# Table stores and the split of pick and gather jobs in a token-table kernel: two tiles in one transfer, 20 and 12 jobs instead of 21 and 11

## The chip, the cores and the metric

The kernel runs on one core of a Trainium2 chip. The metric is the device time of one execution in microseconds (us); lower is better.

## The reference

4096 tokens (32 x 128 integers below 668) go through three layers, and each layer depends on nothing but the token's own embedding:

```
h = token_layer(x)                      # one row of 128 for each of 668 vocabulary entries
h = h + attention(layernorm(h))         # per token: softmax over 16 values of (q - k), times v, a projection, a residual
h = h + ffn(layernorm(h))               # 8 experts 128 -> 512 -> 128, each token by its best expert, weighted
return h                                # [32, 128, 128]
```

The reference's sorting of attention positions is undone before its projection, and nothing is summed over positions. So the output of a token is a function of its id alone.

## The kernel before

The kernel computes a table of all vocabulary rows (668 and one zero row, in 6 tiles of 128 rows) and then gives each of the 4096 tokens its row. The vocabulary rows are sorted by expert (`SORT_ORDER`), go through 13 expert steps (`up`, `gelu`, `down`; TensorE, ScalarE, VectorE), and each finished tile of the sorted table `acc` is announced by the semaphore `tab_done`. The last tile has 29 rows that matter.

The tokens are 32 jobs of 128 tokens, served in two ways:

- Pick jobs (`MM_JOBS`, 21). VectorE writes a one-hot matrix `pick` (table row against token) for every tile, with `is_equal`. TensorE multiplies it with the table, split into three bf16 parts (high, mid, low): three matrix products for each of tiles 0 to 4 and one for tile 5, where the three parts are stacked, so 16 for a job. The jobs go through six banks of PSUM (`MM_PARTS`), one after the other; ScalarE copies each finished bank and stores it from its own DMA queue. Bank 0 is picked while VectorE still writes the `pick` columns of the other banks.
- Gather jobs (`DMA_JOBS`, 11). GpSimd first looks up each token's place in the sorted table (`tok_place`, one indirect DMA for a job, before the table is done). Then the table goes to HBM (`table_rows`), and one indirect DMA for a job gathers the rows. SyncE stores the gathered jobs in the groups of `DMA_PARTS`, each when `rows_got` of its group is full.

The gathers start when `table_out` has counted all six tiles. Tiles 0 to 4 are stored by SyncE, each after its `tab_done`; the first 32 rows of tile 5 by ScalarE, after `tab_done` 6, in `last_high_and_mid`. Between the place lookups and the gathers GpSimd computes the mid and low parts of tiles 0 to 3 (`POOL_TILES`), two instructions a tile. Each engine runs its instructions in the order in which they are written; the waits are semaphores set by hand.

Of the kernel before, what the change touches and what calls it, by code (L numbers as in the profile page):

```python
# [9 lines left out]
F32 = mybir.dt.float32  # L10
# [5 lines left out]
P = 128  # L16
D = 128
# [12 lines left out]
TILES = -(-ROWS // P)  # L30
LAST = ROWS - (TILES - 1) * P
QUARTER = 32
# [7 lines left out]
STEPS = TILES + E - 1  # L40
WIDE = D + 2
JOBS = TOKENS // P
MM_JOBS = 21
DMA_JOBS = JOBS - MM_JOBS
MM_TOKENS = MM_JOBS * P
DMA_TOKENS = DMA_JOBS * P
MM_BANK = 4
MM_PARTS = ((0, 4), (4, 8), (8, 12), (12, 16), (16, 20), (20, 21))
MM_BANKS = len(MM_PARTS)
FIRST_TOKENS = MM_BANK * P  # L50
LAST_OUT = QUARTER

TWO_PI_BELOW = 6.283185
ROUND = 1.5 * 2.0 ** 23
# [31 lines left out]
def build(nc, x_dma, x_mm, phases, vel, vel_scale, consts, token_emb, weights, rows, w1, w2, b2, out):  # L86
    rows_by_expert = nc.dram_tensor("rows_by_expert", [TILES * P, WIDE], F32)
    row_places = nc.dram_tensor("row_places", [P * TILES, 1], U32)
    table_rows = nc.dram_tensor("table_rows", [(TILES - 1) * P + LAST_OUT, D], F32)

# [3 lines left out]
    SORT_EARLY = 2 * P  # L96
    WEIGHED = {5: (0, 2), 6: (2, 4), 7: (4, 6), 8: (6, 8), 9: (8, 10), 10: (10, 11), 11: (11, 12)}
    POOL_TILES = 4
    STAGED = {0: (4, 5), 2: (6, 7, 8), 3: (9, 10, 11)}

    SINE_TILES = ((1, 2, HALF), (2, 4, 0), (4, 6, HALF))
    PAIR_ORDER = (0, 2, 1)
    with ExitStack() as ctx:
        def sb(name, shape, dt=F32):
            return ctx.enter_context(nc.sbuf_tensor(name, shape, dt))

        def sem(name):
            return ctx.enter_context(nc.semaphore(name))
# [90 lines left out]
        acc = sb("acc", [P, TILES, WIDE])  # L199
# [107 lines left out]
        tab_done = sem("tab_done")  # L307
# [29 lines left out]
        table_out = sem("table_out")  # L337
        tok_places = sem("tok_places")

        DMA_PARTS = ((0, 4), (4, 8), (8, 10), (10, DMA_JOBS))  # L340
        rows_got = [sem(f"rows_got{i}") for i in range(len(DMA_PARTS))]
        out_done = sem("out_done")
        ctx.enter_context(nc.allow_low_precision("sums of small whole numbers are exact"))

        def last_rows(t):
            return P if t < TILES - 1 else LAST
# [3 lines left out]
        @block.sync  # L350
        def _(sp):
            sp.dma_start(ph_in[:, :], phases[:, :]).then_inc(phases_in, 16)
            sp.dma_start(rw[:, :], rows[:, :]).then_inc(rw_in, 16)
            sp.dma_start(h[:, 0, :], token_emb[:, :]).then_inc(emb_in, 16)
            sp.dma_start(w[:, :], weights[:, :]).then_inc(w_in, 16)
            sp.dma_start(con[:, :, :], consts[:, :, :]).then_inc(con_in, 16)
            sp.dma_start(vel_gb[:, :, :], vel_scale[:, :, :]).then_inc(scale_in, 16)
            sp.dma_start(tok_in[:, :], x_dma[:, :]).then_inc(tok_loaded, 16)
            sp.dma_start(mm_in[:, :], x_mm.broadcast_to([P, MM_TOKENS])).then_inc(mm_loaded, 16)
            sp.dma_start(w1_sb[:, :, :], w1[:, :, :]).then_inc(w1_in, 16)  # L360
            sp.dma_start(w2_sb[:, :, :, :], w2[:, :, :, :]).then_inc(w2_in, 16)
            sp.dma_start(b2_sb[:, :, :], b2.broadcast_to([P, E, D])).then_inc(b2_in, 16)
            sp.wait_ge(zeros_set, 1)
            sp.dma_start(rows_by_expert.ap()[ROWS:, :], zeros.bitcast(F32)[0:TILES * P - ROWS, 0:WIDE]
                         ).then_inc(tail_zeroed, 16)

            sp.wait_ge(source_cast, 1)
            sp.dma_start(row_places.rearrange("(p t) n -> p (t n)", p=P),
                         source_int[:, :, 0]).then_inc(places_out, 16)

            sp.wait_ge(tail_zeroed, 16)
            sp.wait_ge(rows_sorted, TILES * 16)
            sp.dma_start(acc[:, :, :], rows_by_expert.rearrange("(t p) n -> p t n", p=P)).then_inc(acc_in, 16)

            for t in range(TILES - 1):
                sp.wait_ge(tab_done, t + 1)
                sp.dma_start(table_rows.ap()[t * P:t * P + P, :], acc[:, t, 0:D]).then_inc(table_out, 16)
            for c, (a, b) in enumerate(DMA_PARTS):
                sp.wait_ge(rows_got[c], (b - a) * 16)
                sp.dma_start(out[0:DMA_TOKENS, :].rearrange("(p j) n -> p j n", p=P)[:, a:b, :],  # L380
                             got[:, a:b, :]).then_inc(out_done, 16)
            sp.wait_ge(out_done, 16 * (len(DMA_PARTS) + MM_BANKS))

        @block.gpsimd
        def _(pool):
# [115 lines left out]
            for t in range(TILES):  # L501
                n = last_rows(t)
# [10 lines left out]

            for t in range(POOL_TILES):
                pool.wait_ge(tab_done, t + 1)
# [5 lines left out]
                pool.wait_ge(pool_low_done, t + 1)  # L521

            pool.wait_ge(tok_places, DMA_JOBS * 16)
            pool.wait_ge(table_out, TILES * 16)
            for c, (a, b) in enumerate(DMA_PARTS):
                for j in range(a, b):
                    pool.indirect_dma_start(  # L527
# [4 lines left out]
        def _(act):  # L532
# [96 lines left out]
            def last_high_and_mid():  # L629
                t = TILES - 1  # L630
                act.wait_ge(tab_done, TILES)
                act.dma_start(table_rows.ap()[t * P:t * P + LAST_OUT, :], acc[0:LAST_OUT, t, 0:D]).then_inc(table_out, 16)
                act.activation(last3[0:LAST, :], acc_high[0:LAST, t, :], ACT.Copy).then_inc(high_done, 1)
                act.wait_ge(last_rest_done, 1)
                act.activation(last3[QUARTER:QUARTER + LAST, :], tab_mid[0:LAST, t, :], ACT.Copy).then_inc(mid_done, 1)
# [23 lines left out]
            for c in range(MM_BANKS):  # L659
                a, b = MM_PARTS[c]  # L660
                act.wait_ge(picked, c + 1)
# [7 lines left out]
        def _(pe):  # L669
# [182 lines left out]
            def picking(banks, t, first):  # L852
# [3 lines left out]
                for k in range(1 if last else 3):  # L856
                    if not last:
                        if k == 0:
                            pe.wait_ge(tab_done, t + 1)
                        elif t < POOL_TILES:  # L860
                            pe.wait_ge((pool_rest_done, pool_low_done)[k - 1], t + 1)
                        else:
                            pe.wait_ge((rest_done, low_done)[k - 1], t + 1 - POOL_TILES)
                    else:
# [4 lines left out]
                    for c in banks:  # L869
                        for j in range(*MM_PARTS[c]):  # L870
                            tokens = slice(j * P, (j + 1) * P)
                            i = j - MM_PARTS[c][0]
                            mm = pe.matmul(ps[:, PICK_BANKS[c], i * D:(i + 1) * D],  # L873
# [36 lines left out]
        def _(dve):  # L910
# [256 lines left out]
            def add_bias(b):  # L1167
                dve.wait_ge(down_done, b + 1)
                dve.tensor_tensor(y[:, b, :], ps_y[b % 2],  # L1169
                                  b2_sb[:, one(b, experts[b]), :].rearrange("p a n -> p (a n)"),  # L1170
                                  ALU.add).then_inc(y_read, 1)
# [16 lines left out]
            def rest_and_low(t):  # L1188
# [3 lines left out]
                                  ).then_inc(rest_done, 1)  # L1192
                dve.wait_ge(rest_done, t + 1 - POOL_TILES)
                dve.tensor_tensor(tab_low[:, t, :], tab_rest[:, t, :], tab_mid[:, t, :], ALU.subtract
# [19 lines left out]
            for b in range(STEPS - 1):  # L1214
                add_bias(b)
                for k in STAGED.get(b, ()):
                    experts[k] = expert(k)
# [77 lines left out]
```

## Time and profile before

| | us |
|---|---|
| median of 3 runs (lowest, highest) | 81.8 (81.31, 82.19) |
| the profiled execution, its time | 82.03 |
| its span, first to last instruction | 80.2 |
| TensorE busy | 72.2 (90%) |
| GpSimd busy | 51.8 (65%) |
| VectorE busy | 46.3 (58%) |
| ScalarE busy | 36.3 (45%) |

PE is TensorE's matrix multiplication, PEld its weight load, DVE VectorE, ACT ScalarE, POOL GpSimd, SP SyncE; a "q" behind the name (SPq, ACTq) is the engine's issue of a DMA. Times inside the execution are counted from the span's start. The profiled time is 1.83 us more than its span, and 0.23 us more than the median of the runs. The granted clock of TensorE is at its full level, 2.4 GHz, in all of the span.

### The profile page before, as it was taken

Reading aid. Unit: us, or ns where it says so; the run is one execution under the profiler, and the core shown is the slowest. Engines: PE = TensorE matmul, PEld = TensorE weight load, DVE = VectorE, ACT = ScalarE, POOL = GpSimd, SP = SyncE. Lnnn points to the kernel's source line nnn. Section 1 sums busy time; section 2 is a strip of 40 time slices with the busy share of each in tenths; the row PEclk is TensorE's granted clock in tenths of the full one; section 3 lists DMA queues with packets and bytes.
Section 4 is the critical chain, followed back from the end, with each engine's and each line's share of the span. In section 5 each row is a group of like instructions: output and inputs, shape, how many; then the busy total and the mean of one; then the engine's idle time right before and its main releaser. Section 6 shows DMA issues by size and latency. Waiting matters only on the chain.

```text
span 80.2 us, 2169 instructions
## 1 busy us (share of the span) xinstructions
PE 72.2 (90%) x722; PEld 61.9 (77%) x724; DVE 46.3 (58%) x163; ACT 36.3 (45%) x104; POOL 51.8 (65%) x88
## 2 busy tenths in 40 slices
PE   4999998687998679999999999999999999999940
PEld 1395375356773358989999999999999999999930
DVE  1149976877899798724826795996499800000000
ACT  3986903323335934675266666855532020202040
POOL 7797734960469862867968786878810776867710
PEclk9999999999999999999999999999999999999999
DMA  1879999999610000111104400002210325283755
GB/s 22 216 223 279 326 429 428 426 417 423 251 50 8 0 0 6 33 50 56 35 13 86 114 1 13 1 0 72 59 47 3 131 69 168 65 292 95 229 195 178
DMA packets 5666, 11.04 MB, mean 138 GB/s; under 512 B 1416, under 2 KB 3788, under 8 KB 5272
## 3 DMA queue, kind: packets, MB, share of 16 engines
q1 hardware_dynamic: 3722, 8.37, 29.2%
q10 hardware_dynamic: 990, 1.46, 5.3%
q0 software_dynamic: 944, 1.08, 5.1%
q8 instruction: 6, 0.10, 0.5%
q14 instruction: 4, 0.03, 0.2%
HBM read 8.06 MB, written 2.84 MB: 136 GB/s over the span
## 4 chain that ended last, share of the span: by engine, by line
PE 76%; DVE 14%; ACT 3%; issue 2%; ACTq 0%; DVEq 0%
PE ps L873 23%; PE ps L839 15%; PE ps L848 14%; PE ps L674 6%; PE ps L811 5%; PE ps L710 5%; PE ps L683 4%; DVE sort_pick L1100 2%; DVE stats L951 2%; DVE wide_rows L1007 1%; DVE x L959 1%; ACT attention L662 1%; DVE attention L982 1%; DVE zmax L981 1%; ACT prob L570 1%
## 5 line engine op out<-in xcount | busy, mean ns | idle before, releaser
L626 ACT ACTIVATE act_hid<-ps,w_now 128x128 f32<-128x128 f32 x44 | 12.5, 368 | 7.5 <-PE ps L839 6.9
L527 POOL DMA_INDIRECT attention<-table_rows,tok_place x11 | 11.1, 1005 | 7.0 <-DMA table_rows<-acc 4.0
L848 PE MATMUL ps<-w_sb,act_hid 128*128 (+1 forms) x104 | 13.6, 275 | 0.0
L510 POOL DMA_INDIRECT tok_place<-row_places,tok x11 | 11.0, 998 | 3.4 <-issue 3.4
L848 PEld LDWEIGHTS ps<-w_sb,act_hid 128*128 128x128 f32 x104 | 12.6, 192 | 0.0
L839 PE MATMUL ps<-xT,w_now 128*128 x88 | 11.9, 278 | 0.1
L839 PEld LDWEIGHTS ps<-xT,w_now 128*128 128x128 f32 x88 | 10.7, 192 | 0.4 <-issue 0.3
L674 PE MATMUL ps<-zeros 128*128 128x512 bf16 x26 | 9.8, 485 | 1.2 <-DVE zeros L934 1.2
L873 PE MATMUL ps<-acc,pick 128*128 128x128 bf16 x105 | 10.9, 220 | 0.0
L873 PE MATMUL ps<-tab_rest,pick 128*128 128x128 bf16 x105 | 10.6, 218 | 0.0
L873 PE MATMUL ps<-tab_low,pick 128*128 128x128 bf16 x105 | 10.5, 218 | 0.0
L662 ACT ACTIVATE attention<-ps 128x512 f32<-128x512 f32 (+1 forms) x6 | 3.3, 544 | 14.7 <-PE ps L873 14.7
L503 POOL DMA_INDIRECT rows_by_expert<-wide_rows,source_int x6 | 7.3, 1210 | 3.6 <-issue 3.6
L873 PEld LDWEIGHTS ps<-acc,pick 128*128 128x128 bf16 x105 | 7.3, 97 | 0.0
L873 PEld LDWEIGHTS ps<-tab_rest,pick 128*128 128x128 bf16 x105 | 7.2, 96 | 0.0
L873 PEld LDWEIGHTS ps<-tab_low,pick 128*128 128x128 bf16 x105 | 7.1, 96 | 0.0
L1123 DVE COPY w_now<-w_sb 128x516 f32 x10 | 4.5, 447 | 3.2 <-issue 3.1
L674 PEld LDWEIGHTS ps<-zeros 128*128 128x128 bf16 x28 | 3.3, 124 | 3.7 <-issue 1.7
L1169 DVE TENSOR_TENSOR y<-ps,b_sb 128x128 f32<-128x128 f32 x12 | 3.4, 286 | 4.1 <-PE ps L848 4.1
L438 POOL TENSOR_SCALAR ve<-mv 128x2 f32<-128x2 f32 (+1 forms) x7 | 1.6, 226 | 6.2 <-DVE mv L954 6.1
L1181 DVE SCALAR_TENSOR_TENSOR acc<-y,step_weight,acc 128x128 f32 (+1 forms) x12 | 4.6, 383 | 1.7 <-DVE acc L1181 1.0
L1212 DVE TENSOR_SCALAR pick<-mm_tok,acc 128x512 bf16<-128x512 f16 (+1 forms) x10 | 5.4, 578 | 0.0
(165 smaller groups left out, 136.5 us busy)
## 6 DMA issues: line engine op xcount, KB each, us to landing
w_sb<-w SPq DMA_DIRECT2D x1, 2064.0 KB, 12.9
w_sb<-w SPq DMA_DIRECT2D x1, 2048.0 KB, 17.3
mm_in<-x_mm SPq DMA_DIRECT2D x1, 1344.0 KB, 8.5
out<-attention ACTq DMA_DIRECT2D x5, 256.0 KB
b_sb<-b SPq DMA_DIRECT2D x1, 512.0 KB, 18.1
out<-attention SPq DMA_DIRECT2D x2, 256.0 KB
acc<-rows_by_expert SPq DMA_DIRECT2D x1, 390.0 KB, 3.1
table_rows<-acc SPq DMA_DIRECT2D x5, 64.0 KB, 1.5
```

Source lines behind the costliest of these rows:

```text
L503: pool.indirect_dma_start(out=rows_by_expert.ap()[:, :], out_offset=bass.IndirectOffsetOnAxis(ap=source_int[0:n, t, :], axis=0), in_=wide_ ...
L510: pool.indirect_dma_start(out=tok_place[:, j:j + 1], out_offset=None, in_=row_places.ap()[:, :], in_offset=bass.IndirectOffsetOnAxis(ap=to ...
L527: pool.indirect_dma_start(out=got[:, j, :], out_offset=None, in_=table_rows.ap()[:, :], in_offset=bass.IndirectOffsetOnAxis(ap=tok_place[: ...
L626: act.activation(act_hid[:, b % 2, c, :], ps_hid[b % 2][:, c, :], ACT.Gelu, bias=w1_step[b][:, F + c:F + c + 1]).then_inc(gelu_done, 1)
L662: act.activation(made[:, a:b, :], ps[:, PICK_BANKS[c], 0:(b - a) * D].rearrange("p (j n) -> p j n", n=D), ACT.Copy).then_inc(made_done, 1)
L674: pe.matmul(ps_idle, zeros[:, 0:P], zeros[:, 0:F], start=True, stop=True)
L839: mm = pe.matmul(ps_hid[b % 2][:, c, :], w1_step[b][:, c * P:(c + 1) * P], xT[:, one(b, b - experts[b]), :], start=True, stop=True)
L848: mm = pe.matmul(ps_y[b % 2], act_hid[:, b % 2, c, :], w2_sb[:, one(b, experts[b]), c, :], start=(c == 0), stop=(c == FC - 1))
L873: mm = pe.matmul(ps[:, PICK_BANKS[c], i * D:(i + 1) * D], pick[0:3 * QUARTER, t, tokens] if last else pick[:, t, tokens], last3[:, :] if l ...
L1123: dve.tensor_copy(w1_step[k], w1_sb[:, bass.ds(experts[k], 1), :].rearrange("p a n -> p (a n)")).then_inc(w1_staged, 1)
L1181: ins = dve.scalar_tensor_tensor(acc[:, tile, 0:D], y[:, b:b + 1, :], step_weight[:, b, :], acc[:, tile, 0:D], ALU.mult, ALU.add)
L1212: dve.tensor_scalar(pick[0:n, t, a:b], mm_tok[0:n, a:b], number, None, ALU.is_equal).then_inc(pick_done, 1)
```

## The change

Tiles 4 and 5 of the table are stored by one transfer of SyncE's queue, with all 128 rows of tile 5, once both are done; ScalarE issues no table store any more. GpSimd waits for five transfers instead of six. One job goes from the picks to the gathers: TensorE's fifth bank then holds 3 jobs instead of 4, and the third group of gather stores 3 instead of 2.

```diff
-MM_JOBS = 21
+MM_JOBS = 20
 DMA_JOBS = JOBS - MM_JOBS
...
-MM_PARTS = ((0, 4), (4, 8), (8, 12), (12, 16), (16, 20), (20, 21))
+MM_PARTS = ((0, 4), (4, 8), (8, 12), (12, 16), (16, 19), (19, 20))
...
-LAST_OUT = QUARTER
...
-    table_rows = nc.dram_tensor("table_rows", [(TILES - 1) * P + LAST_OUT, D], F32)
+    table_rows = nc.dram_tensor("table_rows", [TILES * P, D], F32)
...
+    TABLE_PARTS = ((0, 1), (1, 2), (2, 3), (3, 4), (4, 6))
...
-        DMA_PARTS = ((0, 4), (4, 8), (8, 10), (10, DMA_JOBS))
+        DMA_PARTS = ((0, 4), (4, 8), (8, 11), (11, DMA_JOBS))
...
-            for t in range(TILES - 1):
-                sp.wait_ge(tab_done, t + 1)
-                sp.dma_start(table_rows.ap()[t * P:t * P + P, :], acc[:, t, 0:D]).then_inc(table_out, 16)
+            for a, b in TABLE_PARTS:
+                sp.wait_ge(tab_done, b)
+                sp.dma_start(table_rows.rearrange("(t p) n -> p t n", p=P)[:, a:b, :], acc[:, a:b, 0:D]
+                             ).then_inc(table_out, 16)
...
-            pool.wait_ge(table_out, TILES * 16)
+            pool.wait_ge(table_out, len(TABLE_PARTS) * 16)
...
                 act.wait_ge(tab_done, TILES)
-                act.dma_start(table_rows.ap()[t * P:t * P + LAST_OUT, :], acc[0:LAST_OUT, t, 0:D]).then_inc(table_out, 16)
                 act.activation(last3[0:LAST, :], acc_high[0:LAST, t, :], ACT.Copy).then_inc(high_done, 1)
```

## Rows read from the trace of the kernel before

**Rows 1.** The chain that ended last, in order of time: start, length, what

```profile
57.96 18.30 PE ps L873 x320
76.26 0.02 issue
76.28 0.60 ACT attention L662
...
77.30 0.28 ACT attention L662
```

**Rows 2.** Timeline of SP's and ACT's queues near the end

```profile
77.28 0.33 SPq L380 DMA_DIRECT2D out<-attention  x1
```

```profile
77.60 0.34 ACTq L665 DMA_DIRECT2D out<-attention  x1
```

```profile
78.14 0.33 SPq L380 DMA_DIRECT2D out<-attention  x1
```

**Rows 3.** SP's waits from 74 us on: total, times, longest

```profile
SPq L103 <- DMA out<-attention: 1.4, 1, 1.4
```

**Rows 4.** Timeline of POOL: the first two and the last two gathers

```profile
62.44 1.55 POOL L527 DMA_INDIRECT attention<-table_rows,tok_place  x1 [3.97 <-DMA table_rows<-acc]
64.30 0.96 POOL L527 DMA_INDIRECT attention<-table_rows,tok_place  x1 [0.30 <-issue]
...
74.34 0.95 POOL L527 DMA_INDIRECT attention<-table_rows,tok_place  x1 [0.30 <-issue]
75.59 0.95 POOL L527 DMA_INDIRECT attention<-table_rows,tok_place  x1 [0.31 <-issue]
```

**Rows 5.** Timeline from 57.7 us: last two table tiles and their stores

```profile
57.74 0.40 DVE L1181 SCALAR_TENSOR_TENSOR acc<-y,step_weight,acc 128x128 f32 x1 [0.23 <-DVE y L1169]
...
58.17 0.32 SPq L377 DMA_DIRECT2D table_rows<-acc  x1
58.18 0.35 DVE L1230 SCALAR_TENSOR_TENSOR acc<-ps,step_weight,acc 128x128 f32<-128x128 f32 x1
...
58.56 0.34 ACTq L632 DMA_DIRECT2D table_rows<-acc  x1
```

**Rows 6.** The page's DMA issues: KB of each, median us from issue to landing

```profile
table_rows<-acc SPq DMA_DIRECT2D x5, 64.0 KB, 1.5
...
table_rows<-acc ACTq DMA_DIRECT2D x1, 16.0 KB, 3.1
```

**Rows 7.** DMA queues, 59.2 to 60.3 us: packets, MB, share of 16 engines

```profile
q8 instruction: 1, 0.02, 6.7%
q10 hardware_dynamic: 45, 0.02, 5.8%
q1 hardware_dynamic: 30, 0.01, 3.7%
```

**Rows 8.** DMA queues, 60.3 to 61.1 us

```profile
q1 hardware_dynamic: 9, 0.00, 4.4%
q10 hardware_dynamic: 3, 0.00, 1.2%
```

**Rows 9.** Timeline of DVE, 59.5 to 64 us: the pick columns of banks 1 to 5

```profile
59.59 3.57 DVE L1212 TENSOR_SCALAR pick<-mm_tok,acc 128x2176 bf16<-128x2176 f16 x5
...
63.07 0.78 DVE L1212 TENSOR_SCALAR pick<-mm_tok,last_id 96x2176 bf16<-96x2176 f16 x1
```

**Rows 10.** Timeline of POOL: two row scatters, from 37 us

```profile
37.03 0.96 POOL L503 DMA_INDIRECT rows_by_expert<-wide_rows,source_int  x1 [0.30 <-issue]
38.30 1.99 POOL L503 DMA_INDIRECT rows_by_expert<-wide_rows,source_int  x1 [0.31 <-issue]
```

**Rows 11.** Timeline of DVE beside the second of them

```profile
38.31 1.58 DVE L1147 TENSOR_SCALAR mm_tok<-mm_in 128x2688 f16<-128x2688 int32 x1
```

**Rows 12.** Timeline of POOL: last place lookup, table parts of tiles 0 and 3

```profile
53.67 0.95 POOL L510 DMA_INDIRECT tok_place<-row_places,tok  x1 [0.30 <-issue]
54.64 0.42 POOL L516 TENSOR_TENSOR tab_rest<-acc 128x128 f32<-128x128 f32 x1
...
57.59 0.40 POOL L516 TENSOR_TENSOR tab_rest<-acc 128x128 f32<-128x128 f32 x1
58.07 0.40 POOL L519 TENSOR_TENSOR tab_low<-tab_rest 128x128 bf16<-128x128 f32 x1
```

**Rows 13.** Timeline of PE: mid part of tile 3 in bank 0

```profile
60.08 0.39 PE L873 MATMUL ps<-tab_rest,pick 128*128 128x128 bf16 x4
```

## The prediction

> **What bounds the kernel now.** I read the chain that ended last first. Its last long piece is the picks on TensorE, 320 matrix products in 18.30 us without a gap, then two copies of ScalarE [rows 1]. That is 0.0572 us for a product and 0.915 us for a job of 16. The chain follows instructions, so it stops at ScalarE's last copy at 77.58. What came after it are transfers. The queues' timeline shows that the last one issued is not ScalarE's (77.60) but SyncE's, of the last gathered job, at 78.14 [rows 2]. After it SyncE waits 1.4 us for output [rows 3], from 78.47 to 79.87, and the span ends at 80.2. So two paths end within half a microsecond, and the gather path is the later one.
>
> The gather path, read backwards: the last gather starts at 75.59, its store is issued 2.55 us later [rows 2, 4]. The eleven gathers follow each other at (75.59 - 64.30) / 9 = 1.254 us [rows 4]. The first begins at 62.44, after an idle time of 3.97 us that ends with the table's store, and lasts 1.55 us where the others last 0.95 [rows 4]. So two things set its front end: when the table is in HBM, and the first gather's extra 0.6 us.
>
> **The table's landing.** Both last tiles are computed at 58.14 and 58.53; SyncE issues tile 4 at 58.17, ScalarE its 32 rows of tile 5 at 58.56 [rows 5]. By the page a table store of SyncE lands 1.5 us after its issue and the one of ScalarE 3.1 us after it, thus at 61.66 [rows 6]. Read so, ScalarE's queue costs 1.6 us, and taking the store from it wins them. The DMA view says something else. Of q10 (ScalarE's queue) 45 of its 48 packets ran before 60.3, and 3 after; of q1 (SyncE's) 9 packets of the store of tile 4, issued 0.39 us earlier, were just as late [rows 7, 8]. Nine and three packets are one DMA engine's share of either transfer (144 and 48 by 16). At 59.2 that engine began a packet of an instruction fetch: 6.7% of 16 engines over 1.1 us is 1.18 us of one engine [rows 7]. It ends at 60.38, and there the late packets start. So the late landing is not ScalarE's queue, but a fetch that held one of the 16 DMA engines; both queues waited behind it. TensorE runs some 35 instructions per us in the picks (two for each product), and up to bank 0 its instructions are the same in both kernels; a fetch that follows its progress comes at the same point again.
>
> A rule of the Trainium skill bears on this reading. "DMA: Bandwidth & Descriptors", section "Issuing engines are not separate DMA queues", says that transfers issued by different engines run on the same 16 DMA engines, and that spreading them saves issue time only. The trace agrees (both queues' packets were held by one engine); by it the move alone is worth no more than the 0.34 us of an issue. "Runtime: NRT & Kernel Launch", section "Instruction fetch mechanics", says that instructions are refilled in blocks of 16 KiB and calls the cost mostly hidden; here 1.18 us of one engine are not hidden from a transfer that uses all 16.
>
> **The change part by part.** *One transfer for tiles 4 and 5.* It waits for tile 5, so it is issued at 58.56, where ScalarE's was; nothing else is queued on SyncE before the first output store. Its data would start some 0.7 us later, at 59.3, within the fetch. On the held engine it has 16 packets and one for the semaphore, so 17 instead of 12. The 12 took 5.6% of 16 engines in 0.8 us = 0.72 us, or 0.06 each [rows 8]; five more are 0.3 us. Landing then at 61.66 + 0.3 = 61.96. The bounds: 1.5 us after the issue, or 60.1, plus up to 0.4 for twice the packets, if nothing holds an engine [rows 6]; at the upper end 62.3. I take 61.96, since the fetch lies on TensorE's unchanged instructions. The first gather started 0.78 us after the landing, now at 62.74, or up to 0.3 us later than before.
>
> *The first gather.* It lasted until 63.99, and VectorE's last pick column ended at 63.85 [rows 4, 9]. The sixth row scatter also took 1.99 us instead of 0.96 where a VectorE instruction of 1.58 us began with it [rows 10, 11]. So a long VectorE instruction of this form stretches GpSimd's DMA instruction. The picks of banks 1 to 5 shrink from 2176 to 2048 columns; from the first start to the last it is (63.07 - 59.59) / 5 = 0.70 us for an instruction, and 6% of six such are 0.25; I take 0.2, since a part of each is fixed, so they end at 63.65. The first gather ends 0.14 us behind them, at 63.79 (0.95 us from 62.74 would be 63.69). The second starts 0.3 us later, at 64.1, 0.2 us before its old time. The late landing costs nothing, because this cover hides 0.3 us of it; an earlier one would win only if a gather gets through beside the pick columns.
>
> *A twelfth gather.* The last gather is 10 pitches behind the second: 64.1 + 12.54 = 76.64, instead of 75.59. That is +1.05 us on the path that ends last.
>
> *One pick job less.* TensorE, ScalarE's last copy and its store come 0.915 us earlier: the store at 76.7. This path already ended first, so this is worth nothing by itself. But the last outputs then don't share HBM with it. Before, the last store took 1.73 us from its issue to the end of the wait (78.14 to 79.87) where 64 KB stores of the table take 1.5 [rows 2, 3, 6]: 0.23 us less. The third group's store (three jobs) may take some of that back, so I count -0.2 (bounds -0.3 and 0).
>
> *A twelfth place lookup.* GpSimd's mid and low parts start at 55.9 instead of 54.64 and end at 59.7 instead of 58.47 [rows 12]. The tightest reader is TensorE at tile 3's mid part, 60.08 [rows 13]; it comes from GpSimd at 57.99 + 1.25 = 59.24. 0.8 us of cover; without it each 0.1 us would land on the pick path, which then ends 2.5 us ahead of the gather path. GpSimd is ready at 59.7, before any of the landings above. ScalarE's copy of tile 5 comes 0.34 us earlier, off the path. Token loads and conversions change by 5% and lie under other work.
>
> Sum: +1.05 - 0.2 = +0.85 us against the profiled execution: span 81.05, time 82.03 + 0.85 = 82.9. The median of the runs is 0.23 below the profiled one, so 82.65, 1.0% slower.
>
> **The rivals.** *The table lands early* (the reading by queues). Landing at 60.3, first gather at 61.1. If it is stretched to 1.55 as before, the second starts at 62.95 and takes 0.95, the third starts at 64.15, and the last at 64.15 + 9 x 1.254 = 75.44: -0.15, less the 0.2 at the end and the 0.23 to the median, so 81.45. Unstretched, it is 80.9. This one ends on the other side; it decides if the transfer's last packet is through before 60.4. For it speaks that every other table store lands in 1.5 us; against it the fetch that starts 0.1 us before its data. 18%.
>
> *Early landing, but no gather gets through while VectorE writes the pick columns.* The first gather ends at 63.79 whenever it began, and the time is that of the forecast. "SBUF — State Buffer" of the Trainium skill, in its "DVE blocks DMA" warning under "SBUF: two separate sides", says that GpSimd can't write descriptors while a VectorE instruction uses the port pair that both share, and that it goes on when that instruction ends; the 0.14 us above agree, no row shows a gather amid several pick instructions. It is counted with the forecast.
>
> *The late landing is an accident of the profiled execution.* Then the runs before already gather some 1.2 us earlier and end by ScalarE's last store, and one job moved shifts the end from one path to the other: within 0.3 us of 81.8. The change of queue does nothing. 12%.
>
> *It is worse.* The transfer lands after 62.8, or the store of three jobs collides with the last gather, whose transfers have landed between 2.5 and 2.9 us: +1.3 us or more, 83.1. 12%.
>
> **How the numbers follow.** The forecast, 82.65, has 58% with a range of its own of 82.4 to 83.0. About 1% is what a measurement of this kernel can tell from no change, and the forecast lies on that bound: some 0.36 of its 0.58 above it, 0.22 below. Slower by over 1%: 0.36 and 0.12, or 0.48. Within 1%: 0.22, 0.12 and most of the first rival, 0.46. Faster: its unstretched end, 0.06. The range takes in half of the early landing and most of the worse case: 81.4 to 83.2.
>
> **What the profile after would show.** Right: a fetch at about 59.2 us, with late q1 packets until 61.2; a landing near 62, first gather near 62.7, second near 64.1; twelve gathers at 1.25 us, the last at 76.6; the last store at 79.2; ScalarE's last store at 76.7. Wrong: a first gather at or before 61.5, or pick instructions that let gathers through at 0.95 us.

## The result and the profile after

| | before | after |
|---|---|---|
| median of the first timing, 4 runs each | 81.56 us | 83.20 us |
| ratio, 95% interval | | 1.023 [1.017, 1.030] |
| the profiled execution: time, span | 82.03, 80.2 | 82.98, 81.1 |
| all runs of the study, mean (the eight of before_again left out) | 81.76 us (72 runs, 80.6 to 82.7) | 82.95 us (22 runs, 81.5 to 84.0) |
| ratio of these means, 95% interval by resampling | | 1.015 [1.011, 1.018] |

The change is slower. The forecast was 82.65 us, 1.0% slower, with a range from 81.4 to 83.2. The profiled execution took 82.98 us where the sum had 82.9; but the first timing gave 2.3%, more than twice the forecast, and all runs together 1.5%. Executions of this kernel spread over 2 us, and the tabled ratio of each timing leaves out runs more than 1.5% above the fastest of their kernel. So for the experiments the means of all runs stand beside it.

The page after, the chain that ended last:

```profile
PE 51%; DVE 15%; POOL 13%; issue 7%; DMA 3%; ACT 2%; POOLq 2%; DVEq 0%
PE ps L839 15%; POOL attention L528 13%; PE ps L848 13%; PE ps L674 6%; PE ps L811 5%; PE ps L710 5%; PE ps L683 4%; DMA table_rows<-acc 3%; DVE sort_pick L1100 2%; DVE stats L951 2%; POOLq L103 2%; DVE wide_rows L1007 1%; DVE x L959 1%; DVE zmax L981 1%; DVE attention L982 1%
```

The picks on TensorE (L873, 23% before) are gone from it. It now runs over the table store and the gathers (L528).

The timeline after of GpSimd, the first three and the last two gathers (before: [rows 4]), and of the last two output stores of SyncE (before: [rows 2]):

```profile
62.19 1.31 POOL L528 DMA_INDIRECT attention<-table_rows,tok_place  x1 [2.44 <-DMA table_rows<-acc]
63.81 1.03 POOL L528 DMA_INDIRECT attention<-table_rows,tok_place  x1 [0.30 <-issue]
65.14 0.95 POOL L528 DMA_INDIRECT attention<-table_rows,tok_place  x1 [0.30 <-issue]
...
75.19 0.95 POOL L528 DMA_INDIRECT attention<-table_rows,tok_place  x1 [0.30 <-issue]
76.44 0.95 POOL L528 DMA_INDIRECT attention<-table_rows,tok_place  x1 [0.30 <-issue]
```

```profile
78.12 0.33 SPq L381 DMA_DIRECT2D out<-attention  x1
...
79.16 0.33 SPq L381 DMA_DIRECT2D out<-attention  x1
```

ScalarE's last store is issued at 76.63, 2.5 us before SyncE's at 79.16. In the kernel before it was 0.5 us ahead.

The table's last transfer and its neighbours after (before: [rows 5]), then the DMA queues from 59.3 to 60.2 us and from 60.2 to 61.1 us (before: [rows 7, 8]):

```profile
57.77 0.53 DVE L1181 SCALAR_TENSOR_TENSOR acc<-y,step_weight,acc 128x128 f32 x1 [0.23 <-DVE y L1169]
...
58.34 0.35 DVE L1230 SCALAR_TENSOR_TENSOR acc<-ps,step_weight,acc 128x128 f32<-128x128 f32 x1
...
58.72 0.37 SPq L377 DMA_DIRECT2D table_rows<-acc  x1
...
59.22 0.53 POOL L520 TENSOR_TENSOR tab_low<-tab_rest 128x128 bf16<-128x128 f32 x1
```

```profile
q1 hardware_dynamic: 255, 0.12, 45.0%
q8 instruction: 1, 0.02, 6.5%
```

```profile
q1 hardware_dynamic: 17, 0.01, 6.1%
```

These are the rows that the prediction asked for. A transfer of 128 KB is 272 packets; 255 went through by 60.2, and exactly 17, one engine's share, came after. The instruction fetch (q8, 6.5% of 16 engines over 0.9 us = 0.94 us) had that engine. The view of DMA issues gives 2.7 us from the issue to the landing, for a transfer of the queue whose other table stores take 1.5.

**A common origin.** The executions differ by up to 1.7 us before the table is even done, so single rows are compared from T0, the start of VectorE's last instruction on tile 5 (58.18 before, 58.34 after). All numbers are us from T0, one profiled execution each:

| kernel | T0 | first gather | second | last gather | end of span |
|---|---|---|---|---|---|
| before | 58.18 | 4.26 | 6.12 | 17.41 | 22.02 |
| before, second profile | 58.04 | 4.57 | 6.13 | 17.43 | 21.96 |
| after | 58.34 | 3.85 | 5.47 | 18.10 | 22.76 |
| after, second | 57.34 | 4.08 | 5.48 | 18.12 | 22.86 |
| after, third | 57.34 | 4.28 | 5.55 | 18.18 | 23.06 |
| after, fourth | 58.00 | 4.09 | 5.48 | 18.12 | 22.80 |

The means of the last column differ by 22.87 - 21.99 = 0.88 us. That is what the change costs from T0 on.

**Ahead of T0.** T0 itself varies by 1.7 us. Nearly all of that arises in the first 13 us, in how soon TensorE's products become short. These are TensorE's warm-up products (L674) and its first two groups of four products of 256 columns (L710), in before:

```profile
7.29 1.91 PE L674 MATMUL ps<-zeros 128*128 128x512 bf16 x4
10.30 1.97 PE L710 MATMUL ps<-w,attention 128*128 128x256 f32 x4
13.07 1.13 PE L710 MATMUL ps<-w,attention 128*128 128x256 f32 x4 [0.26 <-ACT attention L566]
```

and in after_again:

```profile
10.31 1.09 PE L710 MATMUL ps<-w,attention 128*128 128x256 f32 x4
12.09 1.13 PE L710 MATMUL ps<-w,attention 128*128 128x256 f32 x4 [0.26 <-ACT attention L567]
```

The same four products take 1.97 us in one execution and 1.09 in another, and T0 is 58.18 and 57.34. Which it is does not follow the kernel: after has 1.97, before_again 1.92, jobs_22_10 1.05, and the granted clock reads 1.00 in all of them. From the start of the second group on, T0 follows at a fixed distance: 45.08 to 45.12 us in the five such profiles with 21 or 22 pick jobs, 45.23 to 45.26 in the eight with 20 (the three profiles with a low clock are left out here). So the change costs 0.15 us ahead of T0 as well. Nearly all of it is one VectorE instruction just ahead of T0, L1181, which starts 44.67 us after the second group in before and 44.69 in after, and takes 0.53 us instead of 0.40 [rows 5]. One of GpSimd's instructions on the table parts lies beside it. In before that began 0.15 us ahead of L1181; in after, where twelve place lookups put GpSimd's work later, both begin together, at 57.76 and 57.77. Where none lies beside it, in jobs_22_10, L1181 takes 0.35 us. In the profiles the change costs 0.88 + 0.15 = 1.03 us.

### The profile page after: what moved, and what is told of

It is laid out like the page before. It is cut to its first block, busy times and chain, and to the rows that moved or that the text cites. A ratio compares the mean times of both kernels' runs of the same rounds, so it can differ in the third digit from the quotient of the medians.

```text
span 81.1 us, 2138 instructions
## 1 busy us (share of the span) xinstructions
PE 71.4 (88%) x706; PEld 61.1 (75%) x708; DVE 46.0 (57%) x163; ACT 36.2 (45%) x104; POOL 53.7 (66%) x90
## 4 chain that ended last, share of the span: by engine, by line
PE 51%; DVE 15%; POOL 13%; issue 7%; DMA 3%; ACT 2%; POOLq 2%; DVEq 0%
PE ps L839 15%; POOL attention L528 13%; PE ps L848 13%; PE ps L674 6%; PE ps L811 5%; PE ps L710 5%; PE ps L683 4%; DMA table_rows<-acc 3%; DVE sort_pick L1100 2%; DVE stats L951 2%; POOLq L103 2%; DVE wide_rows L1007 1%; DVE x L959 1%; DVE zmax L981 1%; DVE attention L982 1%
## 5 line engine op out<-in xcount | busy, mean ns | idle before, releaser
L528 POOL DMA_INDIRECT attention<-table_rows,tok_place x12 | 11.8, 988 | 5.8 <-issue 3.4
L511 POOL DMA_INDIRECT tok_place<-row_places,tok x12 | 11.9, 993 | 3.7 <-issue 3.7
L674 PE MATMUL ps<-zeros 128*128 128x512 bf16 x26 | 9.8, 485 | 1.2 <-DVE zeros L934 1.2
L873 PE MATMUL ps<-acc,pick 128*128 128x128 bf16 x100 | 10.6, 220 | 0.0
L873 PE MATMUL ps<-tab_rest,pick 128*128 128x128 bf16 x100 | 10.4, 218 | 0.0
L873 PE MATMUL ps<-tab_low,pick 128*128 128x128 bf16 x100 | 10.2, 218 | 0.0
L662 ACT ACTIVATE attention<-ps 128x512 f32<-128x512 f32 (+2 forms) x6 | 3.2, 526 | 13.6 <-PE ps L873 13.6
L873 PEld LDWEIGHTS ps<-acc,pick 128*128 128x128 bf16 x100 | 7.0, 97 | 0.0
L873 PEld LDWEIGHTS ps<-tab_rest,pick 128*128 128x128 bf16 x100 | 6.9, 96 | 0.0
L873 PEld LDWEIGHTS ps<-tab_low,pick 128*128 128x128 bf16 x100 | 6.8, 96 | 0.0
L674 PEld LDWEIGHTS ps<-zeros 128*128 128x128 bf16 x28 | 3.3, 125 | 3.7 <-issue 1.6
L1181 DVE SCALAR_TENSOR_TENSOR acc<-y,step_weight,acc 128x128 f32 (+1 forms) x12 | 4.5, 375 | 1.7 <-DVE acc L1181 1.0
L440 POOL TENSOR_TENSOR rstd<-ve,neg_half 128x2 f32<-128x2 f32 (+1 forms) x7 | 5.0, 717 | 0.6
```

What stands on the lines that cost most here:

```text
L440: pool.tensor_tensor(r[0:n, at, 0], ve[0:n, at, 0], neg_half[0:n, 0:k], ALU.pow).then_inc(rstd_done, 1)
L511: pool.indirect_dma_start(out=tok_place[:, j:j + 1], out_offset=None, in_=row_places.ap()[:, :], in_offset=bass.IndirectOffsetOnAxis(ap=to ...
L528: pool.indirect_dma_start(out=got[:, j, :], out_offset=None, in_=table_rows.ap()[:, :], in_offset=bass.IndirectOffsetOnAxis(ap=tok_place[: ...
L674: pe.matmul(ps_idle, zeros[:, 0:P], zeros[:, 0:F], start=True, stop=True)
L873: mm = pe.matmul(ps[:, PICK_BANKS[c], i * D:(i + 1) * D], pick[0:3 * QUARTER, t, tokens] if last else pick[:, t, tokens], last3[:, :] if l ...
L1181: ins = dve.scalar_tensor_tensor(acc[:, tile, 0:D], y[:, b:b + 1, :], step_weight[:, b, :], acc[:, tile, 0:D], ALU.mult, ALU.add)
```

## The experiments

Each was timed beside the kernel before, on one chip within a batch. "Means" is the difference between the mean of this kernel's runs and that of the kernel before in the same batch; the ratio has its 95% interval. The last four columns are from T0, in us, in one profiled execution.

| run | ratio | means, us | first gather | second | last | end |
|---|---|---|---|---|---|---|
| after_again | 1.010 [0.999, 1.022] | +0.63 | 4.08 | 5.48 | 18.12 | 22.86 |
| before_again | 1.006 [0.998, 1.013] | +0.23 | 4.57 | 6.13 | 17.43 | 21.96 |
| transfer_alone | 1.012 [1.005, 1.019] | +0.33 | 4.54 | 6.12 | 17.42 | 22.02 |
| jobs_alone | 1.024 [1.015, 1.033] | +1.41 | 4.26 | 5.52 | 18.16 | 23.16 |
| before_fetch_early | 0.999 [0.991, 1.006] | -0.25 | 3.45 | 4.91 | 16.34 | 21.65 |
| after_fetch_early | 1.008 [1.002, 1.013] | +0.35 | 3.47 | 4.82 | 17.45 | 22.09 |
| jobs_22_10 | 1.013 [1.003, 1.022] | +0.25 | 4.64 | 6.30 | 16.35 | 22.47 |
| after_third | 1.025 [1.017, 1.033] | +1.24 | 4.28 | 5.55 | 18.18 | 23.06 |
| after_fetch_earlier | 1.015 [1.008, 1.022] | +0.54 | 2.95 | 4.21 | 16.90 | 21.60 |
| jobs_fetch_earlier | 1.001 [0.995, 1.008] | +0.22 | 2.56 | 4.15 | 16.84 | 21.56 |
| after_busy_end | 1.026 [1.021, 1.031] | +1.72 | 4.35 | 6.13 | 18.69 | 23.17 |
| after_fourth | 1.022 [1.014, 1.030] | +1.47 | 4.09 | 5.48 | 18.12 | 22.80 |
| before_longer | 1.015 [1.002, 1.028] | +0.73 | 3.95 | 5.43 | 16.85 | 22.35 |
| after_gather_less | 1.024 [1.013, 1.036] | +1.10 | 4.24 | 5.50 | 16.88 | 22.41 |

The kernel before itself, timed as before_again, comes out at 1.006: a difference of half a per cent from one batch says nothing.

**The change itself, again** (three timings, no edit).

> The changed kernel, timed again. The sum on record puts it 0.85 us over the kernel before (ratio 1.010). Rival: the profiled execution of before was a long one (82.03 where most runs are near 81.3), so the sum stood on a base some 0.7 us too high and the ratio is 1.018 to 1.023, with the changed kernel itself near 83.0. Second rival: TensorE's granted clock falls in some runs (two of four showed a mean of 0.944 and were 0.4 and 1.0 us longer), and part of the difference is that; then runs with a mean clock near 1.0 lie closer to 1.010.

> The changed kernel, timed once more. The first timing gave a ratio of 1.023 from four runs a side, the second 1.010 with an interval from 0.998 to 1.022. From the start of tile 5's last VectorE instruction to the end of the span the profiles give 22.8 us against 22.0 before: +0.8 us, so a ratio of 1.010. Rival: the change also makes the part ahead of that point longer, and the ratio is near 1.02 again.

> The changed kernel beside the three others, on the same chip and against the same runs of before. From the profiles' latter parts 1.010; from its sixteen runs so far (mean 82.96 us, against 81.85 of 44 runs of before) 1.013.

The second timing agreed with the sum (1.010), the third and fourth did not (1.025, 1.022). The profiles agree with each other and with the sum: +0.88 us from T0 on, within 0.3 us. The means of the runs differ by 1.19 us over all of them, with an interval of 0.9 to 1.5 that holds the profiles' 1.03.

**The kernel before, again** (no edit).

> The kernel before, for a second profile of it. If the first profiled execution was a long one, this one has a span near 79.5 us, and its gathers start or end some 0.7 us earlier than in the first (first gather before 62, or the last output store before 77.6). If the base was right, the span is 80.2 us again, with the first gather at 62.4 and the last at 75.6.

Its span was 80.0 us with the last gather at 75.47 (80.2 and 75.59 in the first). The base of the sum was no long execution. A fetch makes the table's stores late in this profile too, so the late landing was no accident of the first one.

**The transfer alone.** The changed kernel with

```diff
-MM_JOBS = 20
-MM_PARTS = ((0, 4), (4, 8), (8, 12), (12, 16), (16, 19), (19, 20))
+MM_JOBS = 21
+MM_PARTS = ((0, 4), (4, 8), (8, 12), (12, 16), (16, 20), (20, 21))
-        DMA_PARTS = ((0, 4), (4, 8), (8, 11), (11, DMA_JOBS))
+        DMA_PARTS = ((0, 4), (4, 8), (8, 10), (10, DMA_JOBS))
```

> 21 pick jobs and 11 gathers as before, with tiles 4 and 5 in one transfer of SyncE. Theory on record (an instruction fetch holds one DMA engine, whichever queue issues): the table lands near 61.9 us, the first gather starts near 62.7, ends 0.14 us behind the last pick column, and the time is that of before, ratio 0.998 to 1.003. Rival (ScalarE's queue was the slow one): the landing is near 60.3, the first gather starts at 61.1, and the ratio is 0.985 to 0.997.

Every point from T0 on is that of before, to 0.3 us at the first gather and 0.01 us at the last. The transfer landed 3.4 us after its issue by the view of DMA issues; the fetch took 1.57 us of its engine here. SyncE's store was as late as ScalarE's had been: taking the store from ScalarE's queue brought nothing. The measured ratio, 1.012, is above the expected 1.003. The means are only 0.33 us apart, when the kernel before itself came out at +0.23, and the profile shows none of it. So the 1.012 is not shown to be a cost of the transfer.

**The jobs alone.** The kernel before with the job numbers of the change.

```diff
-MM_JOBS = 21
-MM_PARTS = ((0, 4), (4, 8), (8, 12), (12, 16), (16, 20), (20, 21))
+MM_JOBS = 20
+MM_PARTS = ((0, 4), (4, 8), (8, 12), (12, 16), (16, 19), (19, 20))
-        DMA_PARTS = ((0, 4), (4, 8), (8, 10), (10, DMA_JOBS))
+        DMA_PARTS = ((0, 4), (4, 8), (8, 11), (11, DMA_JOBS))
```

> 20 pick jobs and 12 gathers, with the table stores of before (tile 4 from SyncE, 32 rows of tile 5 from ScalarE). Theory on record: all of the change's cost is here, since a twelfth gather is one more pitch of 1.25 us on the path that ends last, and the ratio equals that of the whole change (within 0.003). Rival (the two parts interact, the larger transfer costs by itself): the ratio here is at least 0.007 below the whole change's.

Ratio 1.024, that of the whole change in its first timing; the interval, 1.015 to 1.033, takes in all that the whole change gave but 1.010. No cost of the larger transfer shows. The last gather stands at 18.16 as in the whole change.

**The fetch moved.** TensorE's first ten warm-up products (their results are never read) are cut in four. The columns stay, and the instruction stream is 60 instructions longer ahead of the picks:

```diff
+            def keep_warm_in_parts(n):
+                for _ in range(n):
+                    for q in range(4):
+                        pe.matmul(ps_idle[:, q * P:(q + 1) * P], zeros[:, 0:P], zeros[:, q * P:(q + 1) * P],
+                                  start=True, stop=True)
...
-            keep_warm(6)
+            keep_warm_in_parts(6)
...
-            keep_warm(4)
+            keep_warm_in_parts(4)
```

> The kernel before, with its first ten warm-up products of 512 columns each cut into four of 128: the same columns, but 60 more instructions on TensorE (30 products and 30 weight loads), so the instruction fetch that held a DMA engine from 1.0 us after the start of tile 5's last VectorE instruction comes some 60 instructions sooner, near 1.2 us before it. Theory on record: both last table stores then land 1.5 us after their issue, about 1.9 us after that VectorE instruction starts, and the first gather starts at about 2.7 us after it instead of 4.3. If gathers get through beside the pick columns, the last gather is 0.6 to 1.2 us sooner and ScalarE's last store ends the kernel: ratio 0.992 to 0.997. If they don't, the second gather starts at 6.1 us as before and the ratio is 1.00. Rival (ScalarE's queue is slow by itself): its store still lands 3 us after its issue.

> The changed kernel with the same cut warm-up products. Theory: the table lands 1.6 to 1.9 us after the issue, the first gather starts some 1.1 us sooner than in the changed kernel (near 2.8 us after the start of tile 5's last VectorE instruction instead of 3.9), and the last gather by up to that much: the cost of the twelfth gather is paid back, ratio to before 0.995 to 1.003. Rival (VectorE's pick columns hold the gathers until they end): no gain over the changed kernel, ratio near 1.01.

The fetch came sooner by 0.6 us, not by the 2 us expected. The DMA queues of before_fetch_early from 58.6 to 59.8 us and from 59.8 to 60.4 us:

```profile
q1 hardware_dynamic: 138, 0.06, 18.5%
q10 hardware_dynamic: 45, 0.02, 5.4%
q8 instruction: 1, 0.02, 5.2%
```

```profile
q1 hardware_dynamic: 6, 0.00, 3.3%
q10 hardware_dynamic: 3, 0.00, 1.5%
```

Again three of q10's packets are late, as in [rows 8], but now only until 60.4, and the second gather starts at 4.91 instead of 6.12 from T0. So a fetch 0.6 us sooner brings the gathers 1.2 us forward. In the kernel before that gains little: ScalarE's last store then ends it (issued at 77.72, while the last gather starts at 74.59). In the changed kernel the end comes forward from 22.87 to 22.09, and its ratio is 1.008, above the 0.995 to 1.003 expected.

**The fetch moved further.** The six products ahead of the wait for `onehot_done` are cut as well, 96 instructions in all; once with the change's stores, once with the stores of before, both with 20 and 12 jobs.

```diff
-            keep_warm(6)
+            keep_warm_in_parts(6)
             pe.wait_ge(onehot_done, 1)
```

> The changed kernel with sixteen warm-up products cut into four each (96 instructions more on TensorE instead of 60). With 60 the fetch moved from 1.0 to 0.4 us after the start of tile 5's last VectorE instruction and still met the table's last transfer. Theory: with 96 it ends before that transfer's data starts; the table lands some 1.9 us after its issue, the first gather starts near 3.0 us after that VectorE instruction instead of 3.5, and from there to the end are 21.6 us instead of 22.1 (22.0 in the kernel before): ratio to before 0.993 to 1.000. Rival (the gathers can't start sooner beside the pick columns): first gather at 3.5 us as with 60, ratio 1.004.

> 20 and 12 jobs with the table stores of before and the same sixteen cut products. Theory: with no fetch in the way the queue that stores tile 5 doesn't matter; ScalarE's 32 rows land about 1.5 us after their issue, 0.2 to 0.4 us sooner than the 128 KB transfer, and the time is that of the changed kernel with the same cut, or up to 0.3 us less. Rival (ScalarE's queue is slow by itself): its store lands 3 us after the issue and the time is 1 us more.

In both the fetch is now long over when the last stores begin (it starts at 55.5 and 54.6 us and takes 1.5 and 1.4), and the last stores are not late. After_fetch_earlier from 58.9 to 60.0 us, all 272 packets of its transfer at once:

```profile
q1 hardware_dynamic: 272, 0.13, 39.1%
```

The page's DMA issues of jobs_fetch_earlier, SyncE's and ScalarE's table stores (before: [rows 6]):

```profile
table_rows<-acc SPq DMA_DIRECT2D x5, 64.0 KB, 1.7
...
table_rows<-acc ACTq DMA_DIRECT2D x1, 16.0 KB, 1.4
```

ScalarE's store lands after 1.4 us instead of 3.1, with no edit to it. The queue was never slow; the fetch was in the way. The 128 KB transfer of after_fetch_earlier takes 1.8 us. The timeline of GpSimd in after_fetch_earlier, and of VectorE's pick columns beside it:

```profile
60.85 0.96 POOL L528 DMA_INDIRECT attention<-table_rows,tok_place  x1 [1.54 <-DMA table_rows<-acc]
62.11 1.02 POOL L528 DMA_INDIRECT attention<-table_rows,tok_place  x1 [0.30 <-issue]
63.44 1.01 POOL L528 DMA_INDIRECT attention<-table_rows,tok_place  x1 [0.30 <-issue]
```

```profile
59.48 3.49 DVE L1218 TENSOR_SCALAR pick<-mm_tok,acc 128x2048 bf16<-128x2048 f16 x5
62.90 0.74 DVE L1218 TENSOR_SCALAR pick<-mm_tok,last_id 96x2048 bf16<-96x2048 f16 x1
```

Two gathers begin and end amid the pick columns, at 0.96 and 1.02 us. They are not held until VectorE is through, and the rival that was counted with the forecast is refuted. But they are not free of VectorE either. In jobs_fetch_earlier the first gather takes 1.29 us and ends at 61.79, 0.18 us behind a pick instruction that ended at 61.61. In the changed kernel the first gather, 62.19 to 63.50, ends 0.17 us behind the last pick instruction but one:

```profile
62.59 0.74 DVE L1212 TENSOR_SCALAR pick<-mm_tok,acc 128x2048 bf16<-128x2048 f16 x1
```

And in jobs_alone the gather takes 0.96 us, while the pick instruction beside its end takes 0.81 instead of 0.76:

```profile
63.10 0.96 POOL L527 DMA_INDIRECT attention<-table_rows,tok_place  x1 [2.84 <-DMA table_rows<-acc]
63.76 0.81 DVE L1212 TENSOR_SCALAR pick<-mm_tok,last_id 96x2048 bf16<-96x2048 f16 x1
```

So it is in all sixteen profiles: in twelve the first gather is stretched and ends 0.12 to 0.18 us behind the end of one of the pick instructions, and in four it takes 0.96 us and a pick instruction beside it takes 0.80 to 0.83.

Against the changed kernel after_fetch_earlier ends 1.27 us sooner from T0 (21.60 against 22.87), and its mean is 0.9 us lower relative to the same runs of before. Against the kernel before it is not faster: +0.54 us in the means although it ends 0.4 us sooner from T0, and the ratios, 1.015 and 1.001, miss the 0.993 to 1.000 expected. The cut products cost nothing between the second group of four and T0 (45.24 us, as in the other kernels with 20 pick jobs). Whether they cost something in the first 13 us was not isolated.

**One job the other way.** The kernel before with 22 pick jobs and 10 gathers:

```diff
-MM_JOBS = 21
-MM_PARTS = ((0, 4), (4, 8), (8, 12), (12, 16), (16, 20), (20, 21))
+MM_JOBS = 22
+MM_PARTS = ((0, 4), (4, 8), (8, 12), (12, 16), (16, 20), (20, 22))
-        DMA_PARTS = ((0, 4), (4, 8), (8, 10), (10, DMA_JOBS))
+        DMA_PARTS = ((0, 4), (4, 8), (8, 9), (9, DMA_JOBS))
```

> The other way: 22 pick jobs and 10 gathers, with the stores of before. Both theories: the gather path loses 1.25 us, TensorE's path gains 0.915 us, and since ScalarE's last store is issued 0.5 us ahead of SyncE's in the kernel before, the end moves by about 0.4 to 0.7 us: ratio 1.004 to 1.009. If the gather path were the far later one, the ratio would be below 1.0.

From T0 to the end 22.47 us, +0.48, within what was expected; the ratio, 1.013, is above the expected 1.009, and the means differ by +0.25. By the profiles, one job either way costs; the means, with before_again at +0.23, could not tell.

**Where the rest of the slowdown is.** The profiles give 1.03 us, the means 1.19, and the first timing 1.6. Of the first four runs of the changed kernel two, of 83.39 and 84.02 us, had a mean granted clock of 0.944; the other two, of 82.98 and 83.01, one of 0.997 and 1.0. The profile of jobs_alone (83.88 us) shows such an execution. Here TensorE's products are short sooner than in before, and it runs out of work:

```profile
5.92 1.03 PE L674 MATMUL ps<-zeros 128*128 128x512 bf16 x4
8.56 0.66 PE L698 MATMUL ps<-con,attention 128*128 128x128 f32 x2 [1.61 <-DVE attention L959]
```

The four warm-up products take 1.03 us instead of 1.91 and end at 6.95, and TensorE then stands idle for 1.61 us. The clock falls at 7.8 us and comes back at 14.6; columns as in the page, PE busy first, the clock third from the end:

```profile
7.00:8.00 1.00, 0.00 (x0) 0.00 (x0) 0.94 (x6) 0.84 (x2) 0.85 (x2) 0.89 0.67 225
8.00:9.00 1.00, 0.44 (x2) 0.42 (x3) 0.96 (x6) 0.99 (x2) 0.92 (x3) 0.50 0.98 328
```

0.50 is 1.2 GHz, 1.00 is 2.4 GHz. T0 is then 58.84 instead of 57.1 to 58.4.

The low clock is not the change's doing. The kernel before has it at least as often: of its 68 runs whose clock is on record 24 have a mean between 0.950 and 0.958, and of the 22 of the changed kernel 6 have 0.943 to 0.945. (Only the mean is on record for a run without a profile. Three of the sixteen profiles have a mean below 0.96, and these three have the low clock from about 8 to 14 us; the others never have it there.) The changed kernel is slower with it (83.67 against 82.28 us in the mean) and without it (82.68 against 81.49). That 11 of its 22 runs lie above 83.0 us and none of the 72 of before says no more than that: a shift of 1.2 us carries the slower half over that line. Three kernels were made to find what brings the low clock about, in the belief that the kernel before never has it.

```diff
             # the changed kernel, behind the last pick
+            for _ in range(16):
+                pe.matmul(ps[:, 4, :], zeros[:, 0:P], zeros[:, 0:F], start=True, stop=True)
```

> The changed kernel, with 16 products of 512 columns added behind the last pick, so that TensorE is busy nearly to the end of the span. The part from tile 5's last VectorE instruction on is 0.8 us longer than before in every profile, yet the runs differ by 1.0 to 1.6 us. If the rest comes from how long TensorE was idle at the end of the execution before, the clock at the next start is as in the kernel before, and the ratio is 1.010. Rival (the two have nothing to do with each other): the ratio stays at 1.015 to 1.02.

The mean is +1.72 us, three of six runs have a mean clock of 0.958, and the profile, of the run of 83.83 us, has the low clock from 8 to 14 us and a T0 of 58.83. TensorE's idle time at the end is not the cause.

```diff
             # the kernel before, behind ScalarE's last store
+            act.wait_ge(out_done, 16 * (len(DMA_PARTS) + MM_BANKS))
+            act.activation(prob[:, :, :], pv[:, :, :], ACT.Copy)
```

> The kernel before, with one copy of ScalarE (128 x 768 elements) behind the last output, which makes every execution longer by some 1.0 to 1.2 us and changes nothing ahead of it. If the low clock of TensorE between 8 and 15 us (seen with 20 pick jobs, and in none of the executions of the kernel before) comes with the length of the execution, then runs over 84 us appear here, and the mean is 0.3 to 0.5 us above the added length. If it comes with the 20 jobs, the mean is the mean of before and the added length, and the spread stays 2 us.

The profile, of an execution of 82.81 us, shows the low clock with the job numbers of before. The granted clock from 8 to 14 us:

```profile
8.00:14.00 6.00, 5.52 (x14) 3.52 (x15) 4.37 (x19) 2.21 (x5) 3.45 (x8) 0.50 1.00 389
```

So 20 jobs are not a condition of it. The means differ by 0.73 us, no more than the added copy (0.84 us), and no run went over 84 us; as a test of the length of the execution it is undecided. The expectation's premise, that no execution of the kernel before has the low clock, was wrong, as the 24 runs above show. One thing more stands in this profile. Its second gather starts at 5.43 us from T0 instead of 6.12, and the outputs are complete at 21.27 (the added copy starts at 79.92) instead of 21.69. If other low-clock executions of before are like it, the change costs more than 0.88 us from T0 on in those, as jobs_alone and after_busy_end, with 23.16 and 23.17, suggest; one profile does not show it.

```diff
             # the changed kernel
             for c, (a, b) in enumerate(DMA_PARTS):
-                for j in range(a, b):
+                for j in (range(a, b) if c < 3 else ()):
...
-                sp.wait_ge(rows_got[c], (b - a) * 16)
+                if c < 3:
+                    sp.wait_ge(rows_got[c], (b - a) * 16)
...
-                             got[:, a:b, :]).then_inc(out_done, 16)
+                             got[:, 0:b - a, :] if c == 3 else got[:, a:b, :]).then_inc(out_done, 16)
```

The kernel leaves out the last gather; SyncE stores a copy of the first job's rows in its place, without a wait.

> The changed kernel without its twelfth gather (the twelfth job's rows are a copy of the first job's), so 20 pick jobs and 11 gathers. From tile 5's last VectorE instruction on this takes 1.0 us less than the changed kernel, 21.8 us, and by that alone the mean would be 0.2 us below that of the kernel before (ratio 0.998). If the low clock comes with 20 pick jobs, the mean is 0.3 to 0.5 us above that (ratio 1.002 to 1.004) and some runs lie above 82.7 us. If it comes with the length of the execution, the ratio is 0.998.

+1.10 us in the means. From T0 on it takes 22.41 us, not the 21.8 expected: the store of three jobs is now the one that waits for the last gather; it is issued at 78.37, 3.1 us behind that gather's start, and the span ends 2.4 us later. That is +0.42 of the 1.10. T0 is 45.26 us behind the second group of four products, as in the other kernels with twelve place lookups, which is 0.15 us more than before. The rest, 0.5 us, is open; one of its six runs had the low clock.

## Why the prediction was wrong, point by point

1. *What bounds the kernel* was right: the gather path ended last, ScalarE's 0.5 us ahead of it. Moving the fetch by 0.6 us took 0.34 us off the end of the kernel before and then stopped at ScalarE's store.
2. *The late landing is a fetch, not ScalarE's queue*: right, and shown three ways (17 late packets in the change, transfer_alone with no gain, 1.4 us for ScalarE's store with the fetch moved). Its size, 61.96, was 0.5 us late: the fetch took 0.94 us instead of 1.18, and the landing was at 61.4. In transfer_alone the fetch took 1.57 us and the landing was at 62.1.
3. *The first gather ends with the pick columns*: wrong. It ends with one of the pick instructions, not with the last of them. These end every 0.66 to 0.70 us. In the changed kernel the gather began 3.85 us after T0 and ended at 5.16, behind the one that ended at 4.99; in before it began at 4.26 and ended at 5.81, behind the last, at 5.67. So the second gather starts at 5.5 us from T0 instead of the 5.9 of the sum, in four profiles of the change. The start of the first gather decides it, and not the number of jobs: 3.95 in before_longer (21 pick jobs) gives 5.43, 4.35 in after_busy_end (20) gives 6.13. Between 4.24 and 4.28 it went either way. The stretched scatter of [rows 10, 11] had one VectorE instruction beside it; the sum took six in a row for one.
4. *The twelfth gather*, +1.05: measured +0.71 (18.13 against 17.42), because of step 3; the pitch of 1.254 us held.
5. *Less contention at the end*, -0.2: wrong in sign, and outside its bounds of -0.3 and 0. From the last gather's start to the end are 4.66 to 4.88 us after, 4.53 and 4.61 before: +0.17. The last store was issued 2.72 us behind the last gather instead of 2.55; the store of three jobs, issued at 78.12, lies beside it. That it is the cause is not shown.
6. *A twelfth place lookup* was checked against TensorE's reader alone, and put at nothing. GpSimd's parts of tile 3, later by 1.1 us, now lie beside VectorE's last parts: L1194 takes 0.37 instead of 0.29 us and L1204 0.38 instead of 0.28, so the columns begin 1.59 us after T0 instead of 1.41, and end at 5.67 in both instead of 0.2 us sooner. Ahead of T0 L1181 is stretched in the same way. On the way to T0 this costs 0.15 us, a term that the sum did not have.
7. *The sum*, +0.85, against +0.88 from T0 on: right by luck, through errors of 0.34 and 0.37 us that cancel. With the 0.15 us ahead of T0 the profiles give +1.03, 1.3% of the time.
8. *The forecast of the runs*, 1.0%: this is what failed. Two steps of the prediction are at fault. One is the term of point 6, put at nothing. The other is the last step, which took 0.23 us off the profiled execution to get the median of the runs. In the first timing the median was 0.22 us above the profiled execution (83.20 against 82.98), and the median of before came out at 81.56, not 81.8; so the difference was 1.64 us where the forecast had 0.85. Over all runs it is 1.19. The 0.16 us between that and the profiles' 1.03 lie within the interval; what is left of the first timing's 1.64, another 0.45, is the spread of four runs a side, two of which had the low clock, in the changed kernel 6 of 22 in all. What decides how soon TensorE's products become short in an execution is open.

## What to carry to other kernels

When one small transfer lands late, list the packets of every queue in that stretch before blaming the queue that issued it: if the late ones are one engine's share of all transfers in flight, something holds that DMA engine, and a few instructions more or fewer on the fetching engine move it. Where two paths end within half a microsecond of each other, moving a job can cost both ways, as it did in the profiles here. Where executions spread by 2%, measure the change from a common point in each profile, and the first part separately, from an earlier common point. And before putting a low clock down to the change, count it in the runs of the kernel before.

## What the runs showed of the hardware

An instruction fetch (0.02 MB in one packet) held one DMA engine for 0.9 to 1.6 us, and transfers of both hardware queues waited for it; with it out of the way the same store landed in 1.4 instead of 3.1 us. "Runtime: NRT & Kernel Launch" of the Trainium skill, section "Instruction fetch mechanics", calls crossing such a block mostly hidden; for the fetching engine that agrees with the gapless picks, for a transfer that needs all 16 engines it does not. Sixty more instructions early on TensorE moved this fetch by 0.6 us only, and ninety-six by more than 3: its time did not follow the instruction count in proportion.

Beside back-to-back pick instructions of VectorE GpSimd's first gather either took 0.96 us, against 0.95 without them, and a pick instruction beside it took 0.80 to 0.83 us instead of 0.75; or it was stretched to between 1.04 and 1.55 us, and ended 0.12 to 0.18 us behind one of them. Later gathers amid them took 1.01 to 1.08 us.

TensorE's four first products of 256 columns took 1.97 us in one execution of a kernel and 1.09 in another, while the granted clock read 1.00 in both (after and after_again); T0 was 1.0 us apart.
